# Attention scores: one fp32 product against three fp32r products of split queries and keys

### Which function is being tuned?

```python
def _L0_gnn_ref(input_graph, adj, Wq, bq, Wk, bk, Wv, bv, beta):
    q = _split_heads(input_graph @ Wq + bq)
    k = _split_heads(input_graph @ Wk + bk)
    v = _split_heads(input_graph @ Wv + bv)
    scores = jnp.einsum('bhqd,bhkd->bhqk', q, k) / jnp.sqrt(jnp.asarray(HD, input_graph.dtype))
    adj_e = adj[:, None, :, :]
    scores = scores + beta * adj_e
    scores = jnp.where(adj_e > 0, scores, jnp.asarray(-9000000000000000.0, scores.dtype))
    probs = jax.nn.softmax(scores, axis=-1)
    out = jnp.einsum('bhqk,bhkd->bhqd', probs, v)
...
def _L3_gnn_ref(x, encoding_bias, Wq, Wk, Wv, bv, Wo, bo):
    q = (x @ Wq.T).reshape(B, N, NUM_HEADS, HEAD)
...
    a = jnp.einsum('bnhd,bmhd->bhnm', q, k) * SCALE + encoding_bias[:, None, :, :]
...
    a = jax.nn.softmax(a, axis=-1)
...
    o = jnp.einsum('bhnm,bmhd->bnhd', a, v).reshape(B, N, HIDDEN)
    return o @ Wo.T + bo
```

### Which lines change?

Queries and keys are kept in two fp32r parts each: ScalarE writes the high part of a projected tile (with the bias, without the scale), and VectorE reads the same PSUM bank again and writes the low part, what is left after the high part is subtracted. The bank counts as taken only then. Each score product of a head becomes three that accumulate: high by high, high by low, low by high. The query scale is no longer in the projection: the bias addition to the scores becomes one instruction that multiplies by the scale and adds the bias.

```diff
--- before.py
+++ after.py
@@ -518,8 +518,8 @@
     ps_s = [ps(f"ps_s{i}") for i in range(2)]
     ps_pt = [ps(f"ps_pt{i}") for i in range(2)]
     ps_o = ps("ps_o")
-    qT = [sb(f"qT{i}", [P, C, G * P], F32) for i in range(2)]
-    kT = [sb(f"kT{i}", [P, C, G * P], F32) for i in range(2)]
+    qT_hi, qT_lo, kT_hi, kT_lo = ([sb(f"{n}{i}", [P, C, G * P], F32R) for i in range(2)]
+                                  for n in ("qT_hi", "qT_lo", "kT_hi", "kT_lo"))
 
     v_hi, v_mid, v_lo = ([sb(f"v_{part}{i}", [P, G, H * VS], BF16) for i in range(2)] for part in ("hi", "mid", "lo"))
     v32 = [sb(f"v32_{i}", [P, D], F32) for i in range(2)]
@@ -538,10 +538,8 @@
         hole = sb("hole", [P, G, P], F32)
         beta_col = sb("beta_col", [P, 1], F32)
         b_cols = sb("b_cols", [P, 2, C], F32)
-        bs_cols = sb("bs_cols", [P, 2, C], F32)
         cols = [(b_cols[:, 0], bq), (b_cols[:, 1], bk)]
         hole_ready, soft_ready, bias_ready = sem("hole_ready"), sem("soft_ready"), sem("bias_ready")
-        bs_ready = sem("bs_ready")
     else:
         am = [sb(f"am{i}", [P, H], F32) for i in range(2)]
         rcm = sb("rcm", [P, H], F32)
@@ -552,7 +550,7 @@
         xb_done, oT_turned, oT_hi_done, oT_lo_done, y_made = (
             sem(n) for n in ("xb_done", "oT_turned", "oT_hi_done", "oT_lo_done", "y_made"))
 
-    qk_taken = sem("qk_taken")
+    qk_hi_done, qk_taken = sem("qk_hi_done"), sem("qk_taken")
     v_taken = sem("v_taken")
     v_hi_done, v_rest_done, v_mid_done, v_lo_done = (
         sem(n) for n in ("v_hi_done", "v_rest_done", "v_mid_done", "v_lo_done"))
@@ -642,8 +640,11 @@
             if due(u - 1):
                 pe.wait_ge(scores_taken, u - 1)
             for c in range(C):
-                last = nc.tensor.matmul(ps_s[n % 2][:, c * P:(c + 1) * P], qT[par][lo:lo + HD, c, g * P:(g + 1) * P],
-                                        kT[par][lo:lo + HD, c, g * P:(g + 1) * P], start=True, stop=True)
+                mm, out = nc.tensor.matmul, ps_s[n % 2][:, c * P:(c + 1) * P]
+                q_hi, q_lo, k_hi, k_lo = (t[par][lo:lo + HD, c, g * P:(g + 1) * P] for t in (qT_hi, qT_lo, kT_hi, kT_lo))
+                mm(out, q_hi, k_hi, start=True, stop=False)
+                mm(out, q_hi, k_lo, start=False, stop=False)
+                last = mm(out, q_lo, k_hi, start=False, stop=True)
             last.then_inc(scores_done, 1)
 
         def project(j, par, k):
@@ -761,14 +762,13 @@
 
             if not real(j):
                 return
-            oc, dst = t // 2, (qT, kT)[t % 2][par]
+            oc, dst = t // 2, (qT_hi, kT_hi)[t % 2][par]
             act.wait_ge(ph.proj_done, TILES * j + t + 1)
             if t == 0:
                 if due(UNITS * (j - 1)):
                     act.wait_ge(scores_done, UNITS * (j - 1))
-            b = bs_cols[:, t % 2, oc:oc + 1] if masked else 0.0
-            nc.scalar.activation(dst[:, oc, :], ph.ps_proj[t % 2][:], ACT.Identity, bias=b,
-                                 scale=q_scale if t % 2 == 0 else 1.0).then_inc(qk_taken, 1)
+            b = b_cols[:, t % 2, oc:oc + 1] if masked else 0.0
+            nc.scalar.activation(dst[:, oc, :], ph.ps_proj[t % 2][:], ACT.Identity, bias=b).then_inc(qk_hi_done, 1)
 
         def exponentials(q, n):
             if not real(q):
@@ -816,7 +816,7 @@
 
         def iteration(j, par):
             if masked and isinstance(j, int) and j == 0:
-                act.wait_ge(bs_ready, 1)
+                act.wait_ge(ph.rows_in, 16 * (5 - 1))
             for n in range(SLOTS):
                 ph.first_hi(act, j, n)
                 ph.next_hi(act, j, n)
@@ -852,10 +852,6 @@
                 nc.vector.memset(v_mid[i][:], 0.0)
                 nc.vector.memset(v_lo[i][:], 0.0)
             dve.wait_ge(ph.rows_in, 16 * (5 - 1) if masked else 32)
-            if masked:
-                for i, scale in enumerate((q_scale, 1.0)):
-                    last = nc.vector.tensor_scalar(bs_cols[:, i], b_cols[:, i], scale, None, ALU.mult)
-                last.then_inc(bs_ready, 1)
 
         def bias_scores(q, back, par, n):
 
@@ -871,8 +867,8 @@
             if due(u - 1):
                 dve.wait_ge(exp_done, u - 1)
             b = (bias[par] if masked else ph.adj[par])[:, g, :]
-            nc.vector.tensor_tensor(sc[n % 2][:], chunks(ps_s[n % 2]), over(b, C, 1), ALU.add)\
-                .then_inc(scores_taken, 1)
+            nc.vector.scalar_tensor_tensor(out=sc[n % 2][:], in0=chunks(ps_s[n % 2]), scalar=q_scale, in1=over(b, C, 1),
+                                           op0=ALU.mult, op1=ALU.add).then_inc(scores_taken, 1)
             dve.wait_ge(scores_taken, u + 1)
             nc.vector.tensor_reduce(nm[n % 2][:], sc[n % 2][:], AX.X, ALU.max, negate=True)\
                 .then_inc(negmax_done, 1)
@@ -880,6 +876,21 @@
                 heads_of_unit = am[g % 2][:].rearrange("p (c r) -> p c r", r=HPC)[:, :, n % 4]
                 nc.vector.tensor_reduce(heads_of_unit, sc[n % 2][:], AX.X, ALU.max, apply_absolute_value=True)\
                     .then_inc(absmax_done, 1)
+
+        def take_qk_lo(j, par, t):
+
+            if not real(j):
+                return
+            oc = t // 2
+            hi, lo = (qT_hi, kT_hi)[t % 2][par], (qT_lo, kT_lo)[t % 2][par]
+            dve.wait_ge(qk_hi_done, 2 * C * j + t + 1)
+            if masked:
+                nc.vector.scalar_tensor_tensor(out=lo[:, oc, :], in0=ph.ps_proj[t % 2][:], scalar=b_cols[:, t % 2, oc:oc + 1],
+                                               in1=hi[:, oc, :].bitcast(F32), op0=ALU.add, op1=ALU.subtract)\
+                    .then_inc(qk_taken, 1)
+            else:
+                nc.vector.tensor_tensor(lo[:, oc, :], ph.ps_proj[t % 2][:], hi[:, oc, :].bitcast(F32), ALU.subtract)\
+                    .then_inc(qk_taken, 1)
 
         def take_v(j, par, g):
             if not real(j):
@@ -973,7 +984,9 @@
                 q, _, m = lagged(j, n, PLAN["pt_lo"])
                 take_probs_lo(q, m)
                 for t in TAKE[n]:
-                    if t >= 2 * C:
+                    if t < 2 * C:
+                        take_qk_lo(j, par, t)
+                    else:
                         take_v(j, par, t - 2 * C)
                 for _, g in due_in(n, PLAN["stats"]):
                     ph.norm_stats(dve, j + 1, 1 - par, g)
```

### What did one profiled run look like?

One profiled execution on the slowest core, in us unless ns is written; L12 is line 12 of the kernel. 1 busy time (PEld: TensorE's weight loads), 2 busy tenths in 40 slices (PEclk: granted clock), 3 DMA queues, 4 the chain that ended last, 5 costly groups with the idle time before them and its releaser, 6 DMA issues. The chain is left out here.

```text
span 3303.8 us, 73085 instructions
## 1 busy us (share of the span) xinstructions
PE 3111.7 (94%) x24000; PEld 2684.9 (81%) x24000; DVE 2482.9 (75%) x6286; ACT 1700.4 (51%) x4221; POOL 942.5 (29%) x1021
## 2 busy tenths in 40 slices
PE   7999999999899998899995999998799999999998
PEld 6888888888788887799995888886687888888887
DVE  5777777777588887577776688777687877777876
ACT  5666666666444544244443343343465555555654
POOL 1111111111044444055554244455221121211210
PEclk9999999998799999899997999999899999999997
DMA  2101011011211111222232212211101001011000
GB/s 79 46 24 47 33 38 46 24 51 43 64 55 66 67 67 67 94 96 95 95 100 93 66 66 67 67 56 55 67 24 38 32 24 46 24 36 34 24 27 20
DMA packets 147164, 178.54 MB, mean 54 GB/s; under 512 B 5824, under 2 KB 146880, under 8 KB 146880
## 3 DMA queue, kind: packets, MB, share of 16 engines
q1 hardware_dynamic: 146880, 174.74, 16.1%
HBM read 111.81 MB, written 62.91 MB: 53 GB/s over the span
## 5 line engine op out<-in xcount | busy, mean ns | idle before, releaser
L781 ACT ACTIVATE l_pr<-l_sc,l_nm 128x128 f32<-128x128 f32 x1536 | 501.8, 394 | 75.2 <-DVE l_nm L877 58.5
L645 PE MATMUL l_ps_s<-l_kT,l_qT 32*128 32x128 f32 x3072 | 497.4, 296 | 23.5 <-DVE l_sc L874 14.7
L645 PEld LDWEIGHTS l_ps_s<-l_kT,l_qT 32*128 32x128 f32 x3072 | 396.9, 193 | 116.3 <-issue 89.4
L997 POOL TENSOR_TENSOR l_v_rest<-l_v,l_v_hi 128x384 f32<-128x384 f32 x128 | 113.6, 887 | 953.8 <-ACT l_v_hi L801 953.5
L474 PE MATMUL l_ps_proj<-w_hi,l_hT_hi 128*128 128x384 f32 x960 | 368.8, 384 | 9.0 <-DVE l_lin L1789 6.8
L792 ACT ACTIVATE l_pt_hi<-l_ps_pt 128x384 f16<-128x384 f32 x512 | 247.4, 483 | 234.2 <-PE l_ps_pt L683 233.2
L898 DVE SCALAR_TENSOR_TENSOR l_pt_lo<-l_ps_pt,l_pt_hi 128x384 f16<-128x384 f32 x512 | 282.2, 551 | 75.8 <-ACT l_pt_hi L792 70.4
L476 PE MATMUL l_ps_proj<-w_hi,l_hT_lo 128*128 128x384 f32 x960 | 323.7, 337 | 0.0
L475 PE MATMUL l_ps_proj<-w_lo,l_hT_hi 128*128 128x384 f32 x960 | 323.4, 337 | 0.0
L877 DVE TENSOR_REDUCE l_nm<-l_sc 128x3 f32<-128x384 f32 x512 | 283.2, 553 | 17.5
L465 PE MATMUL l_ps_proj<-l_hT_hi,w_hi 128*128 128x512 f32 x576 | 262.2, 455 | 20.0 <-issue 12.7
(11 more groups left out here) (289 smaller groups left out, 8924.8 us busy)
## 6 DMA issues: line engine op xcount, KB each, us to landing
l_x<-mid SPq DMA_DIRECT2D x32, 768.0 KB, 4.6
mid<-l_x SPq DMA_DIRECT2D x30, 768.0 KB, 4.0
l_x<-in_x_dram SPq DMA_DIRECT2D x16, 768.0 KB, 4.9
l_adj<-in_adj_dram SPq DMA_DIRECT2D x48, 256.0 KB, 4.8
l1a_x<-mid SPq DMA_DIRECT2D x16, 768.0 KB, 7.1
l1b_x<-mid SPq DMA_DIRECT2D x16, 768.0 KB, 6.5
h_mid<-l1a_cs SPq DMA_DIRECT2D x15, 768.0 KB, 4.6
mid<-l1b_x SPq DMA_DIRECT2D x15, 768.0 KB, 7.8
```

The costliest lines, as they stand in the source:

```text
L645: last = nc.tensor.matmul(ps_s[n % 2][:, c * P:(c + 1) * P], qT[par][lo:lo + HD, c, g * P:(g + 1) * P], kT[par][lo:lo + HD, c, g * P:(g + ...
L781: last = nc.scalar.activation(pr[n % 2][:, c, :], sc[n % 2][:, c, :], ACT.Exp, bias=nm[n % 2][:, c:c + 1])
```

### How fast was the old version?

| | |
|---|---|
| time, median of 3 runs | 3296.3 us (3286.59 to 3299.91) |
| span of the profiled execution | 3303.8 us |
| busy: PE, PEld, DVE, ACT, POOL | 3111.7, 2684.9, 2482.9, 1700.4, 942.5 us |
| score products, L645: PE, PEld instructions | 3072 and 3072; busy 497.4 and 396.9 us |
| bias addition to scores, L874, 128x384 | 0.54 us (one of the timeline at 301.80 us) |
| VectorE's two-operation reading of PSUM, L898, 128x384 | 0.551 us, mean of 512 |
| ScalarE taking a query or key tile, L770, 128x512 | 0.69 us (one of the timeline at 305.35 us) |

### What did the forecast say?

The prediction took TensorE to bound both attention phases and summed 3296 + 169 (added loads) + 5 (TensorE waiting on VectorE's subtractions) = 3470 us, range 3400 to 3560, with chances 0.03 faster, 0.03 same, 0.94 slower.

### What happened to the run time?

The kernel now needs 6.1% more time.

The changed kernel takes 3494.6 us (3481.94 to 3508.45, 4 runs) against 3294.3 us of the kernel before beside it: 200 us more, a ratio of 1.0608 with an interval of 1.0576 to 1.064. The profiled execution's span grows from 3303.8 to 3491.6 us.

What follows compares the result with a forecast made beforehand.

Steps and rivals of the forecast that it cites:

- The main cause: Score products in attention: three more loads a unit at 0.11 us, 0.33 us over 512 units, 169 us more.
- TensorE sets the pace in attention: Both attention phases: TensorE busy 97 to 98%, so its added work lengthens the kernel nearly one for one.
- the load, not the streaming, is the floor: Score products: fp32r products cannot follow each other faster than a load's 0.11 us, even with columns halved from 256.
- The worse case: Score products: fp32r at 128 columns streams in 0.22 us, nine take 2.0 us, the kernel near 3900 us.
- The strongest way not to end slower: Score products: short fp32r products overlap loads, nine take 0.54 us, the kernel about 3200 us.
- the allowance for VectorE: 192 new subtractions, some 0.7 us each, add about 134 us to VectorE; 5 us allowed for TensorE waiting.
- The fused bias addition and the scale: Score bias addition on VectorE stays at 0.55 us; removing the projection's scale frees nothing on the path.

### Why was the prediction right in its main term and wrong in a small one?

- **The main cause.** A score product in fp32 is two loads of weights and two passes; in its place stand three fp32r products with a load each, so a unit of three heads has nine loads instead of six, and each takes 0.11 us that nothing hides. With nine products and no subtraction at all the kernel took 3470.2 us, 173 us above the 3297.0 of the kernel before on the same chip. The forecast took 0.11 us a load from the trace of before, three more a unit and 512 units, and had 169 us; how near that comes is in part luck, as the point on the clock says.
- **That TensorE sets the pace in attention.** It held: the trace after has TensorE busy 95 to 98% in the middle of both attention phases, and of the 0.33 us of loads added to a unit 0.29 came through at the full clock.
- **That the load, not the streaming, is the floor.** It held, and two runs show it. With the two correction products cut to 64 streamed columns the kernel took 3486.6 us and the loads stayed 0.11 us apart; with one of the three loads cut to 64 columns it took 3428.4 us, 66 us less than the 3494.6 of the change, and the next load came after 0.06 us. The Trainium skill's page "TensorE: Matmul & The Clock Gate", section "LDWEIGHTS (loading the stationary operand)", says that a load takes its columns divided by 1.2, in ns, whatever the contraction: an estimate of 107 ns for 128 columns and 53 for 64. The trace agrees at the full clock, with 0.11 and 0.06 us, and these loads have 32 rows only. At a granted clock of 0.50 they come 0.22 us apart, and there the measurement decides.
- **The worse case, fp32r as slow at 128 columns as two fp32 passes.** It did not come: the trace has nine products a unit 0.11 us apart, not 0.22. Its price was a little low: against the forecast's own 0.66 us for six loads, 9 x 0.22 us is 1.32 us more a unit and the kernel near 3970 us, where it had 3900.
- **The strongest way not to end slower, nine products in 0.54 us because short fp32r products hide their loads.** (Against 0.66 us that would give about 3235 us, where the forecast had 3200.) It did not come either, for the load's sake: even products of 64 columns did not come closer together than 0.11 us. The Trainium skill's same page, section "Back-to-back issue gap", gives about 81 ns for each of a stream of products of 128 columns with their loads. The fp32r products here measure 0.11 us, and the measurement decides.
- **The step that failed: the allowance for VectorE.** The forecast gave the 192 subtractions 5 us, since about 134 us of work would fit into a fifth of free time. Their own length was priced well: 0.75 us each in l0 and 0.69 in l3, where the forecast had 0.7. With the later release of the banks they cost 24 us in the changed kernel (3494.6 against 3470.2 with nine products and no subtractions), and 56 us when the products alone were put back to fp32 (3352.8 against 3297.0). Free time in sum is not free time where it is needed: VectorE works in order, and in the run with fp32 products it stood 173 us ahead of the subtractions until ScalarE had written the high part. Behind it stood results that TensorE needs: the waits for the low parts of the probabilities rose from 5.2 to 21.3 us, those for the low parts of the output from 6.0 to 15.3 us, and 9.7 us of waiting for the low parts of the next input were new. TensorE's products waited only 2.1 us for the projection bank itself. In the changed kernel the first two are 7.7 and 3.4 us, in sum no more than in the kernel before, although VectorE stands 230 us ahead of its subtractions: the longer products may leave it more time, which would fit the smaller cost there. Its 24 us show against the run with nine products and no subtractions, in the idle time ahead of TensorE's loads: 8.4 us against 1.3 ahead of the output projection, 6.6 us where there was none ahead of the transposes of the output, 35.6 against 29.3 ahead of the values, and 5.9 us of waiting for the subtractions themselves ahead of the projections, which that run has not. All this is read from the waits; how much is the subtraction's own 0.7 us and how much the standing ahead of it was not run apart.
- **The fused bias addition and the scale.** The addition took 548 ns before and 548 ns after, as forecast.
- **The clock, and the luck in 169 us.** The forecast gave every unit 0.33 us more, at the full clock. In the timeline at that clock it is 0.29 us, from 0.86 us before to 1.15 after (a unit's first score load to the next other load), or 512 x 0.29 = 148 us: three more loads at 0.11 us, but 0.05 us less from the last load of a unit to the load behind it (303.77 - 303.51 = 0.26 us after; before, 0.86 - 5 x 0.11 = 0.31). Where the granted clock is 0.50, a unit goes from 1.57 us before to 2.11 after, 0.54 us more. Added over every score load of the two traces, the time to the start of the next load grows from 462.6 us before to 617.2 in the run with nine products and no subtractions: 154.6 us, 117.4 of them at the full clock and 37.2 at the half, of the 3467.3 - 3303.8 = 163.5 us by which these two spans differ. So a price a unit that was too high and half-clock stretches that were not counted met near the 173 us of the medians. These medians differ in the mean clock too, 0.945 to 0.947 against 0.952 to 0.957 before; what that adds outside the score products was not run apart.

### What carries over to other kernels?

Before an fp32 product is split into three fp32r products, count the loads of weights and set them beside the streamed columns: at 128 columns fp32 costs two loads and the split three, 0.11 us each here. With more columns to each load it can come out the other way. The timeline of the kernel before has both kinds at 384 columns in l2, first two fp32 products of two passes each, then the first and the fourth of a row of fp32r products:

```profile
1962.36 0.81 PE L1662 MATMUL l_ps_c<-l_lin,l_atT 128*128 128x384 f32 x2
1963.00 0.81 PE L1663 MATMUL l_ps_c<-l_lin,l_atT 128*128 128x384 f32 x2
...
1964.18 0.33 PE L474 MATMUL l_ps_proj<-w_hi,l_hT_hi 128*128 128x384 f32 x1
...
1964.70 0.34 PE L474 MATMUL l_ps_proj<-w_hi,l_hT_hi 128*128 128x384 f32 x1
```

The fp32 product takes 1963.00 - 1962.36 = 0.64 us, and three fp32r products 1964.70 - 1964.18 = 0.52 us. At that length three products would be an estimated 0.12 us shorter than the one in fp32; no run here made that change.

And price an instruction added to a queue that works in order by the wait ahead of it as well as by its own length.

### What did the hardware show that was not expected?

Weight loads of these types follow the granted clock: 0.11 us from one to the next at 1.00, and 0.22 us at 0.50, while the fp16 loads of the values have a record of 0.10 us at the one and 0.10 to 0.11 at the other. So at the half clock the three more loads cost 0.54 us a unit instead of 0.29.

An fp32 pass of 384 columns takes longer than an fp32r product of them: 0.32 us (two passes in 0.64) against 0.17. At 128 columns this gain is gone, as an fp32 pass and an fp32r load both take 0.11 us there.
